# First key products of a cross-attention layer: weight split first, the four leading products ahead of the third transpose

## The chip, the cores and the metric

The kernel runs on 1 core of one Trainium2 chip. The metric is the device time of one execution in microseconds (us). The kernel before takes 252.59 us (median of 3 runs, 252.51 to 252.63).

## The reference, cut to what matters

The layer takes 128 latent rows `x` (128x256), cross-attends to a context of 2048 rows of 128 elements, then runs a gated mixer and a mixture of 16 experts, all in float32. The change touches the beginning of the cross-attention:

```
xn = layernorm(x)                      # 128x256
q = (xn @ Wq) -> 16 heads of 128;  k = (ctx @ Wk) -> 16 heads of 128;  v = (ctx @ Wv)
q = rmsnorm(q, gq);  k = rmsnorm(k, gk)      # over each head's 128 elements
attn = softmax(q k^T / sqrt(128));  x = x + (attn v) @ Wo
```

The keys themselves are needed only for their norms (the scores are taken from `ctx` and a product of Wk with q), but they are computed in full: 16 tiles of 128 context rows by 4 groups of 512 columns of Wk.

## The kernel before, in words

There is no scheduler: each engine's program is written out by hand, and semaphores alone order the engines against each other. Every engine issues in the order in which its code stands.

Products that need float32 accuracy are made from two halves each: `hi`, the operand rounded to the matmul's float32r, and `lo`, the rest. `three_passes` (L506 to L509) is hi x hi, hi x lo, lo x hi, three matmuls into one bank.

The beginning runs as follows, with the names that matter:

- SP loads `ctx` in four chunks (semaphores `ld_ctx[0..3]`), each of them four tiles of 128 context rows, then `x`, `Wq`, the rest of `Wk` and more. ACT loads the first 512 columns of `Wk` (`ld_wk[0]`).
- PE: a matrix `ident` comes from POOL, `keep_warm(WARM[0])` runs five products of it that nobody uses, and `turn_ctx(n)` turns chunk n (four 128x128 transposes) into `pre_bank[n % 2]`, which is bank 6 for even n and bank 7 for odd n. A turn may write its bank only when chunk n-2 has left it (`pre_a` counts ACT's copies, `pre_v` DVE's).
- ACT: `ctx_half(n)` copies the turned chunk into `ctxT_hi`; `wk_half(0)` makes `wk_hi` from the loaded Wk.
- DVE: `ctx_low(n)` makes `ctxT_lo` from the same bank minus `ctxT_hi`; `wk_low(0)` makes `wk_lo`.
- PE: `k_unit(s)` computes key tiles 2s and 2s+1 (K0, K1, ...) with `three_passes` into banks 0 to 3 in turn. Even tiles are squared and summed by ACT (L918, `k_sq`), odd ones go through DVE's `bn_stats` (L1098, `k_bn`); PE waits for these counts before it writes a bank again.
- DVE also computes the layer norm of `x`: statistics (L1016, L1017), the variance `var` (L1021), POOL's `inv_root` (L330, the power -0.5, `rstd`), and `xn` (L1025). PE turns `xn` (the XN turn), ACT copies it out, and the q products (L549) follow.
- POOL splits `ctx` untransposed for a much later stage: `ctx_hi` (L450, one input) and `ctx_lo` (L453, two inputs) for each of four chunks, with `inv_root` between the second and the third. Then it refines the inverse norms of q (`newton`) and of the keys.

Slots: the main loop of each engine runs over s; `turn_ctx(3)`, `ctx_half(3)` and `ctx_low(3)` stand in slot 1, the XN turn in slot 3, the q products in slots 4 to 7.

Of the kernel before, what the change touches and what calls it, by code (L numbers as in the profile page):

```python
# [29 lines left out]
P = 128  # L30
# [3 lines left out]
def perceiver_layer(nc, x, ctx, Wq, Wk, Wv, Wo, gq, gk, gamma, beta, W_in, W_out, dt, router_w,  # L34
# [8 lines left out]
    BANK = 512  # L43
# [22 lines left out]

    R_TURN = 5
    V_AT = 4
    WARM = (5, 1)

    E_AT = (SLOTS - 4, SLOTS - 1)
    WK_AT = (4, 6, 16)
# [11 lines left out]
    ctxT_hi = at("ctxT_hi", [C, NKEY], 16, F32R)  # L84
# [150 lines left out]
    def k_home(n):  # L235

        return k_bank[n % 4 if n < 2 * EARLY else n % 2]
# [65 lines left out]
    with block:  # L303
# [21 lines left out]
        def inv_root(pool, n, i):  # L325

            if n == 0:
                pool.wait_ge(mhalf_made, 1)
            pool.wait_ge(var_ready, n + 1)
            pool.tensor_tensor(out=rstd[:, i:i + 1], in0=var[:, i:i + 1], in1=mhalf[0:T, :],  # L330
                               op=ALU.pow).then_inc(rstd_ready, 1)
# [108 lines left out]
        @block.gpsimd  # L440
        def _(pool):
            pool.memset(ident[:, :], 0.0).then_inc(ident_made, 1)
            pool.wait_ge(ident_made, 1)
            pool.affine_select(out=ident[:, :], in_=ident[:, :], compare_op=ALU.not_equal, fill=1.0, base=0,
                               pattern=[[-1, P]], channel_multiplier=1).then_inc(ident_made, 1)
            pool.memset(mhalf[:, :], -0.5).then_inc(mhalf_made, 1)
            for i in range(4):
                pool.wait_ge(ld_ctx[i], 16)
                t0, t1 = 4 * i, 4 * i + 4
                pool.tensor_scalar(out=ctx_hi[:, t0:t1, :], in0=ctx_sb[:, t0:t1, :], scalar1=1.0, scalar2=0.0,  # L450
                                   op0=ALU.mult, op1=ALU.add).then_inc(ctx_hi_done, 1)
                pool.wait_ge(ctx_hi_done, i + 1)
                pool.tensor_tensor(out=ctx_lo[:, t0:t1, :], in0=ctx_sb[:, t0:t1, :],  # L453
                                   in1=ctx_hi[:, t0:t1, :].bitcast(F32), op=ALU.subtract).then_inc(ctx_lo_done, 1)
                if i == 1:
                    inv_root(pool, 0, 0)
            newton(pool, rq[:, :], qsq[:, :], ta[:, 0:H], 0, rq_ready)
            for g in range(G):
                mean_squares(pool, g)
                pool.wait_ge(kv_ready, g + 1)  # L460
                key_norms(pool, g)
                pool.wait_ge(rk_ready, g + 1)
            pool.wait_ge(k_done, G * KT)
            pool.memset(before[:, :, :], 1.0).then_inc(before_made, 1)
            pool.wait_ge(before_made, 1)
            pool.affine_select(out=before[:, :, :], in_=before[:, :, :], compare_op=ALU.is_gt, fill=0.0, base=0,
                               pattern=[[1, E], [-1, E]], channel_multiplier=0).then_inc(before_made, 1)
            inv_root(pool, 1, 1)
            inv_root(pool, 2, 0)
            inv_root(pool, 3, 0)  # L470
            pool.tensor_scalar(out=x2[:, :], in0=x2s[:, :], scalar1=float(DM), scalar2=0.0, op0=ALU.mult,
                               op1=ALU.add).then_inc(x2_ready, 1)
# [3 lines left out]
        def _(pe):  # L476
# [22 lines left out]
            def turn_ctx(n):  # L499
                pe.wait_ge(ld_ctx[n], 16)  # L500
                turn(CTX0 + n, [turned(ctx_sb[:, 4 * n + i, :]) for i in range(4)])

            for n in range(3):
                turn_ctx(n)

            def three_passes(dst, w_hi, w_lo, m_hi, m_lo):  # L506
                nc.tensor.matmul(dst, w_hi, m_hi, start=True, stop=False)  # L507
# [3 lines left out]
            def k_unit(s):  # L511
                g = s // UNITS
                for t in (2 * (s % UNITS), 2 * (s % UNITS) + 1):
                    n = KT * g + t
                    if k_before(n) > 0:
                        pe.wait_ge((k_sq, k_bn)[t % 2], k_before(n))
                    if g == G - 1 and t == 2 * R_TURN:
                        pe.wait_ge(rkT_ready, g)
                    if t == 0:
                        pe.wait_ge(wk_lo_done, g + 1)  # L520
                        pe.wait_ge(wk_hi_done, g + 1)
                    if g == 0 and t % 4 == 0:
                        pe.wait_ge(pre_v, t // 4 + 1)
                        pe.wait_ge(pre_a, t // 4 + 1)
                    c0 = slice(t * P, t * P + P)
                    w0 = slice(g * BANK, g * BANK + BANK)
                    three_passes(k_home(n)[:, :], ctxT_hi[:, c0], ctxT_lo[:, c0],
                                 wk_hi[:, w0], wk_lo[:, w0]).then_inc(k_done, 1)

# [262 lines left out]
        def _(act):  # L792
# [7 lines left out]
            def ctx_half(i):  # L800
                act.wait_ge(pre_t, i + 1)
                nc.scalar.activation(ctxT_hi[:, i * BANK:i * BANK + BANK], pre_bank[i % 2][:, :],
                                     ACT.Copy).then_inc(pre_a, 1)

            ctx_half(0)
            wk_half(0)
            ctx_half(1)
            ctx_half(2)

# [188 lines left out]
        def _(dve):  # L998
# [38 lines left out]
            def ctx_low(i):  # L1037
# [2 lines left out]
                nc.vector.tensor_tensor(out=ctxT_lo[:, c0], in0=pre_bank[i % 2][:, :],  # L1040
                                        in1=ctxT_hi[:, c0].bitcast(F32), op=ALU.subtract).then_inc(pre_v, 1)

            ctx_low(0)
            wk_low(0)
            ctx_low(1)
            ctx_low(2)

# [274 lines left out]
```

## Time and profile before

| | |
|---|---|
| median of the runs | 252.59 us |
| the profiled execution's own time | 251.81 us |
| its span | 250.1 us |
| PE busy | 240.8 us, 96% |
| DVE, ACT, POOL busy | 178.5, 163.4, 38.2 us |
| granted TensorE clock | 1.00 |
| share of PE in the chain that ended last | 85% |

The profile is of one execution. It gives start and duration of each instruction, and for each idle stretch of an engine what ended it. The chain that ended last is followed back from the final instruction: at each step to whatever released it. Matmul records overlap, since a matmul's end is modelled and the next one starts before it; the distance from start to start is what one costs on PE. In this kernel that is about 0.23 us for 512 columns.

### The profile page before, as it was taken

To read this page: it belongs to the slowest core of one execution; us is meant where nothing else is said; L and a number is where in the kernel's file an instruction comes from. 1 tells how busy PE (TensorE), PEld (TensorE's weight loads), DVE (VectorE), ACT (ScalarE), POOL (GpSimd) and SP (SyncE) were. 2 spreads that over 40 slices of the span, in tenths; PEclk is the share of its full clock that TensorE was granted. 3 is DMA by queue.
4 is the path that set the end of the run, shared out by engine and by line. 5 is a ranking of instruction groups with operands and counts; after the bars stand their busy time and mean duration, and the time that the engine had idled before them with its cause. 6 is when DMAs were issued, how large, how long until landed. Compare 5 with 4: busy or idle time off the path is not lost.

```text
span 250.1 us, 4112 instructions
## 1 busy us (share of the span) xinstructions
PE 240.8 (96%) x1271; PEld 197.8 (79%) x1271; DVE 178.5 (71%) x486; ACT 163.4 (65%) x495; POOL 38.2 (15%) x110
## 2 busy tenths in 40 slices
PE   6899999999999999999999999999999978999995
PEld 5666868788888888888888888888888865888884
DVE  0975685788887877876875978848557769886631
ACT  2867987678678568466662576539555766886522
POOL 3730374233025000116000000000000012000000
PEclk9999999999999999999999999999999999999999
DMA  6999400845544404314444244019997920000000
GB/s 195 406 378 349 128 0 7 338 157 180 173 172 168 169 5 170 101 67 169 170 134 164 85 170 168 1 16 369 380 357 212 336 102 0 0 0 3 3 0 21
DMA packets 21349, 37.64 MB, mean 151 GB/s; under 512 B 2368, under 2 KB 17744, under 8 KB 18896
## 3 DMA queue, kind: packets, MB, share of 16 engines
q1 hardware_dynamic: 21184, 37.13, 43.2%
q10 hardware_dynamic: 144, 0.26, 0.3%
q8 instruction: 10, 0.16, 0.3%
q14 instruction: 11, 0.09, 0.1%
HBM read 37.12 MB, written 0.26 MB: 150 GB/s over the span
## 4 chain that ended last, share of the span: by engine, by line
PE 85%; DVE 6%; POOL 4%; issue 2%; DMA 1%; ACT 1%; DVEq 0%; POOLq 0%; ACTq 0%
PE bank L612 11%; PE bank L507 10%; PE bank L509 10%; PE bank L508 10%; PE bank L632 6%; PE bank L630 6%; PE bank L631 6%; PE bank L778 5%; PE bank L549 3%; PE bank L749 3%; PE bank L751 3%; PE bank L750 3%; PE bank L671 2%; DMA ctx_sb<-in_ctx 1%; PE bank L489 1%
## 5 line engine op out<-in xcount | busy, mean ns | idle before, releaser
L899 ACT ACTIVATE pT_hi<-bank 128x512 fp32r<-128x512 f32 x63 | 37.2, 595 | 38.6 <-PE bank L612 38.6
L1159 DVE TENSOR_TENSOR pT_lo<-bank,pT_hi 128x512 fp32r<-128x512 f32 x63 | 43.4, 690 | 24.0 <-ACT pT_hi L899 23.2
L1115 DVE CUSTOM_DVE_ANT_0 prob<-bank,rbc 128x512 f32<-128x512 f32 x64 | 43.1, 684 | 1.6
L918 ACT ACTIVATE bank<-bank 128x128 f32<-128x128 f32 x128 | 34.2, 269 | 13.5 <-PE bank L509 13.2
L612 PE MATMUL bank<-ident,prob 128*128 128x128 f32 x256 | 38.4, 272 | 0.0
L612 PEld LDWEIGHTS bank<-ident,prob 128*128 128x128 f32 x256 | 31.5, 140 | 8.2 <-DVE pT_lo L1159 0.4
L1098 DVE BATCH_NORM_STATS2 bn<-bank 128x6 f32<-128x128 f32 x128 | 28.3, 284 | 10.8 <-PE bank L509 10.7
L630 PE MATMUL bank<-pT_hi,ctx_hi 128*128 128x512 f32 (+1 forms) x65 | 30.5, 469 | 0.0
L851 ACT ACTIVATE prob<-prob,nmax 128x2048 f32<-128x2048 f32 x15 | 30.0, 1999 | 0.0
L507 PE MATMUL bank<-wk_hi,ctxT_hi 128*128 128x512 f32 x64 | 27.6, 431 | 0.0
L507 PE MATMUL bank<-ctxT_hi,u_hi 128*128 128x512 f32 x64 | 25.6, 400 | 0.0
L632 PE MATMUL bank<-pT_lo,ctx_hi 128*128 128x512 f32 (+1 forms) x65 | 25.5, 392 | 0.0
L631 PE MATMUL bank<-pT_hi,ctx_lo 128*128 128x512 f32 (+1 forms) x65 | 25.3, 389 | 0.0
L509 PE MATMUL bank<-ctxT_hi,u_lo 128*128 128x512 f32 x64 | 25.2, 394 | 0.0
L509 PE MATMUL bank<-wk_hi,ctxT_lo 128*128 128x512 f32 x64 | 25.1, 393 | 0.0
L508 PE MATMUL bank<-wk_lo,ctxT_hi 128*128 128x512 f32 x64 | 25.0, 391 | 0.0
L508 PE MATMUL bank<-ctxT_lo,u_hi 128*128 128x512 f32 x64 | 24.9, 389 | 0.0
L918 ACT ACTIVATION_READ_ACCUMULATOR bank<-bank 128x1 f32 x128 | 24.5, 191 | 0.0
L1147 DVE TENSOR_TENSOR gu_lo<-guw,gu_hi 128x896 fp32r<-128x896 f32 x16 | 17.4, 1085 | 1.8 <-ACT gu_hi L887 1.7
L330 POOL TENSOR_TENSOR rstd<-var,mhalf 128x1 f32<-128x1 f32 x4 | 2.2, 553 | 93.1 <-DVE var L1021 93.1
L887 ACT ACTIVATE gu_hi<-guw 128x896 fp32r<-128x896 f32 x16 | 15.2, 956 | 0.0
L507 PEld LDWEIGHTS bank<-wk_hi,ctxT_hi 128*128 128x128 f32 x64 | 12.1, 188 | 3.5 <-issue 1.0
(172 smaller groups left out, 425.2 us busy)
## 6 DMA issues: line engine op xcount, KB each, us to landing
rbc<-rk_rows SPq DMA_DIRECT2D x16, 1024.0 KB, 4.8
dww<-in_L_ffn_down_proj SPq DMA_DIRECT2D x2, 1792.0 KB, 13.1
guw<-in_L_ffn_gate_proj SPq DMA_DIRECT2D x4, 672.0 KB, 5.7
guw<-in_L_ffn_up_proj SPq DMA_DIRECT2D x4, 672.0 KB, 7.0
wq_sb<-in_L_xattn_Wq SPq DMA_DIRECT2D x1, 2048.0 KB, 10.5
wo<-in_L_xattn_Wo SPq DMA_DIRECT2D x1, 2048.0 KB, 17.9
ctx_sb<-in_ctx SPq DMA_DIRECT2D x4, 256.0 KB, 4.7
wv<-in_L_xattn_Wv SPq DMA_DIRECT2D x1, 1024.0 KB, 12.5
```

The lines of the kernel that those rows point to most:

```text
L507: nc.tensor.matmul(dst, w_hi, m_hi, start=True, stop=False)
L508: nc.tensor.matmul(dst, w_hi, m_lo, start=False, stop=False)
L509: return nc.tensor.matmul(dst, w_lo, m_hi, start=False, stop=True)
L612: last = nc.tensor.transpose(t_home(m, j), prob[g % 2][:, j, kt * P:kt * P + P], ident[:, :])
L630: nc.tensor.matmul(dst, ctx_hi[:, kt, :], hi, start=(kt == 0), stop=False)
L631: nc.tensor.matmul(dst, ctx_lo[:, kt, :], hi, start=False, stop=False)
L632: last = nc.tensor.matmul(dst, ctx_hi[:, kt, :], lo, start=False, stop=(kt == KT - 1 and n == len(parts) - 1))
L851: nc.scalar.activation(row, row, ACT.Exp, bias=nmax[:, h:h + 1], accum_out=psum_[:, h:h + 1]).then_inc(p_ready, 1)
L899: nc.scalar.activation(pT_hi[:, m % PT, :], t_bank[m % 2][:, :], ACT.Copy).then_inc(hi_done, 1)
L918: last = nc.scalar.activation(kj, kj, ACT.Square, accum_out=ssq[:, g, j, t:t + 1])
L1115: nc.vector.tensor_tensor_reduce(out=prob[g % 2][:, j, c0], in0=s_bank[n % 3][:, :], in1=rbc[h % 2][:, c0], scale=1.0, scalar=-3.0e38, op0 ...
L1159: nc.vector.tensor_tensor(out=pT_lo[:, m % PT, :], in0=t_bank[m % 2][:, :], in1=pT_hi[:, m % PT, :].bitcast(F32), op=ALU.subtract).then_in ...
```

## The change

What it does:

1. ACT runs `wk_half(0)` before `ctx_half(0)`, and DVE `wk_low(0)` before `ctx_low(0)`.
2. PE: after the turns of chunks 0 and 1 it issues the hi x hi product of key tiles K0 to K3 (banks 0 to 3), having waited for `wk_hi_done` and `pre_a` of chunk 0. Only then comes the turn of chunk 2. In `k_unit` the first four tiles have just their two remaining passes.
3. POOL: `inv_root(pool, 0, 0)` stands before the four splits of `ctx` and no longer between the second and the third.
4. `WARM[0]` is 6, not 5.

```diff
-    WARM = (5, 1)
+    WARM = (6, 1)
@@ gpsimd
             pool.memset(mhalf[:, :], -0.5).then_inc(mhalf_made, 1)
+            inv_root(pool, 0, 0)
             for i in range(4):
...
-                if i == 1:
-                    inv_root(pool, 0, 0)
@@ tensor
-            for n in range(3):
+            for n in range(2):
                 turn_ctx(n)
+            pe.wait_ge(wk_hi_done, 1)
+            pe.wait_ge(pre_a, 1)
+            for t in range(4):
+                nc.tensor.matmul(k_home(t)[:, :], ctxT_hi[:, P * t:P * t + P], wk_hi[:, 0:BANK], start=True, stop=False)
+            turn_ctx(2)
@@ k_unit
+                    if n < 4:
+                        nc.tensor.matmul(k_home(n)[:, :], ctxT_hi[:, c0], wk_lo[:, w0], start=False, stop=False)
+                        nc.tensor.matmul(k_home(n)[:, :], ctxT_lo[:, c0], wk_hi[:, w0], start=False,
+                                         stop=True).then_inc(k_done, 1)
+                        continue
@@ scalar
+            wk_half(0)
             ctx_half(0)
-            wk_half(0)
@@ vector
+            wk_low(0)
             ctx_low(0)
-            wk_low(0)
```

PE, from the second turn on, before: the turn of chunk 2 (the one that waits for ld_ctx2) stands ahead of every key product. Bank 6 is the turn's, banks 0 and 1 are the key tiles'.

```order
L489 MATMUL bank7<-ident_117,ctx_sb_76 128x128 [waits ld_ctx1]
L489 MATMUL bank7<-ident_117,ctx_sb_76 128x128 x3
L489 MATMUL bank6<-ident_117,ctx_sb_76 128x128 [waits pre_v,pre_a,ld_ctx2]
L489 MATMUL bank6<-ident_117,ctx_sb_76 128x128 x3
L507 MATMUL bank0<-wk_hi_53,ctxT_hi_51 128x512 [waits pre_v,pre_a,wk_hi_done,wk_lo_done]
L508 MATMUL bank0<-wk_lo_54,ctxT_hi_51 128x512
L509 MATMUL bank0<-wk_hi_53,ctxT_lo_52 128x512
```

PE, the same place, after:

```order
L488 MATMUL bank7<-ident_117,ctx_sb_76 128x128 [waits ld_ctx1]
L488 MATMUL bank7<-ident_117,ctx_sb_76 128x128 x3
L507 MATMUL bank0<-wk_hi_53,ctxT_hi_51 128x512 [waits pre_a,wk_hi_done]
L507 MATMUL bank1<-wk_hi_53,ctxT_hi_51 128x512
L507 MATMUL bank2<-wk_hi_53,ctxT_hi_51 128x512
L507 MATMUL bank3<-wk_hi_53,ctxT_hi_51 128x512
L488 MATMUL bank6<-ident_117,ctx_sb_76 128x128 [waits pre_v,pre_a,ld_ctx2]
L488 MATMUL bank6<-ident_117,ctx_sb_76 128x128 x3
L532 MATMUL bank0<-wk_lo_54,ctxT_hi_51 128x512 [waits pre_v,pre_a,wk_hi_done,wk_lo_done]
L533 MATMUL bank0<-wk_hi_53,ctxT_lo_52 128x512
```

Four 512-column products now stand between the turn of chunk 1 and the turn of chunk 2; the remaining passes of K0 keep their place behind that turn.

POOL, from the making of `mhalf` to the first Newton step, before: the power that gives `rstd` (L330) stands behind two splits.

```order
L446 MEMSET mhalf_135 128x1
L450 TENSOR_SCALAR ctx_hi_49<-ctx_sb_76 128x512 [waits ld_ctx0]
L453 TENSOR_TENSOR ctx_lo_50<-ctx_sb_76,ctx_hi_49 128x512 [waits ctx_hi_done]
L450 TENSOR_SCALAR ctx_hi_49<-ctx_sb_76 128x512 [waits ld_ctx1]
L453 TENSOR_TENSOR ctx_lo_50<-ctx_sb_76,ctx_hi_49 128x512 [waits ctx_hi_done]
L330 TENSOR_TENSOR rstd_133<-var_134,mhalf_135 128x1 [waits var_ready,mhalf_made]
L450 TENSOR_SCALAR ctx_hi_49<-ctx_sb_76 128x512 [waits ld_ctx2]
L453 TENSOR_TENSOR ctx_lo_50<-ctx_sb_76,ctx_hi_49 128x512 [waits ctx_hi_done]
```

POOL, the same place, after:

```order
L446 MEMSET mhalf_135 128x1
L330 TENSOR_TENSOR rstd_133<-var_134,mhalf_135 128x1 [waits var_ready,mhalf_made]
L451 TENSOR_SCALAR ctx_hi_49<-ctx_sb_76 128x512 [waits ld_ctx0]
L454 TENSOR_TENSOR ctx_lo_50<-ctx_sb_76,ctx_hi_49 128x512 [waits ctx_hi_done]
L451 TENSOR_SCALAR ctx_hi_49<-ctx_sb_76 128x512 [waits ld_ctx1]
L454 TENSOR_TENSOR ctx_lo_50<-ctx_sb_76,ctx_hi_49 128x512 [waits ctx_hi_done]
```

All four splits now stand behind the power; in both orders one `ctx_hi` and one `ctx_lo` follow directly on it.

## Rows read from the trace of the kernel before

**Rows 1.** Chain that ended last, 5.7 to 13.3 us: start us, us, what.

```profile
5.73 0.61 ACT ctxT_hi L802
...
6.36 0.70 DVE ctxT_lo L1040
7.06 0.14 issue
...
9.92 0.80 DVE bn L1098 x4
10.72 0.59 DVE ctxT_lo L1040
11.31 1.46 DVE xn L1025
...
12.81 0.44 PE bank L489 x2
```

**Rows 2.** Timeline of PE: start us, us, engine, line, what [idle before].

```profile
1.59 2.50 PE L494 MATMUL bank<-ident 128*128 128x128 f32 x10 [1.59 <-POOL ident L444]
4.58 1.81 PE L489 MATMUL bank<-ident,ctx_sb 128*128 128x128 f32 x8 [0.49 <-DMA ctx_sb<-in_ctx]
7.19 0.63 PE L489 MATMUL bank<-ident,ctx_sb 128*128 128x128 f32 x4 [0.80 <-DVE ctxT_lo L1040]
7.76 0.50 PE L507 MATMUL bank<-wk_hi,ctxT_hi 128*128 128x512 f32 x1
8.11 0.40 PE L508 MATMUL bank<-wk_lo,ctxT_hi 128*128 128x512 f32 x1
...
9.05 0.40 PE L509 MATMUL bank<-wk_hi,ctxT_lo 128*128 128x512 f32 x1
9.29 0.60 PE L489 MATMUL bank<-ident,ctx_sb 128*128 128x128 f32 x4
```

**Rows 3.** Timeline of ACT, the same columns (ACTq is its queue).

```profile
0.80 0.41 ACTq L793 DMA_DIRECT2D wk_sb<-in_L_xattn_Wk  x1
...
6.22 0.62 ACT L797 ACTIVATE wk_hi<-wk_sb 128x512 fp32r<-128x512 f32 x1
```

**Rows 4.** Line L793, the transfer of Wk's first part: from issue to landing.

```profile
DMA to landing us min/median/max: 3.9/3.9/3.9
```

**Rows 5.** Timeline of DVE, the same columns as of PE.

```profile
8.49 0.69 DVE L1040 TENSOR_TENSOR ctxT_lo<-bank,ctxT_hi 128x512 fp32r<-128x512 f32 x1 [0.18 <-ACT ctxT_hi L802]
...
16.26 0.69 DVE L1034 TENSOR_TENSOR wk_lo<-wk_sb,wk_hi 128x512 fp32r<-128x512 f32 x1 [0.69 <-ACT wk_hi L797]
```

**Rows 6.** Timeline of POOL, the same columns.

```profile
10.07 0.56 POOL L330 TENSOR_TENSOR rstd<-var,mhalf 128x1 f32<-128x1 f32 x1 [1.21 <-DVE var L1021]
10.61 0.62 POOL L450 TENSOR_SCALAR ctx_hi<-ctx_sb 128x512 fp32r<-128x512 f32 x1
11.31 1.29 POOL L453 TENSOR_TENSOR ctx_lo<-ctx_sb,ctx_hi 128x512 fp32r<-128x512 f32 x1
...
28.64 0.21 POOL L420 TENSOR_TENSOR ta<-rq 128x16 f32<-128x16 f32 x1 [14.04 <-DVE rq L1011]
```

**Rows 7.** Line L1025 elsewhere: duration ns min/median/max, first and last start, form.

```profile
L1025 DVE TENSOR_SCALAR xn<-x,mv,rstd x1: 414/414/414, 200.9 to 200.9; 128x256 f32<-128x256 f32 x1
```

**Rows 8.** Timeline around 20 us: last square of q's first bank (ACT), third q product (PE).

```profile
18.51 0.22 ACT L830 ACTIVATION_READ_ACCUMULATOR junk_a<-bank 128x1 f32 x1
...
20.70 0.59 PE L549 MATMUL bank<-wq_sb,xnT 128*128 128x512 f32 x1
```

**Rows 9.** Wq: issue on SP's queue (timeline) and KB, us to landing (DMA issues).

```profile
3.11 0.45 SPq L340 DMA_DIRECT2D wq_sb<-in_L_xattn_Wq  x1
...
wq_sb<-in_L_xattn_Wq SPq DMA_DIRECT2D x1, 2048.0 KB, 10.5
```

**Rows 10.** Line L489, starts from 4.5 to 6.45 us: columns as in rows 7.

```profile
L489 PE MATMUL bank<-ident,ctx_sb x8: 273/421/473, 4.6 to 6.1; 128*128 128x128 f32 x8
```

**Rows 11.** PE's waits over the whole span, the longest after its first instruction: us in total, times, longest us.

```profile
PE bank L489 <- DVE ctxT_lo L1040: 0.8, 1, 0.8
```

## The prediction, made before the changed kernel ran

> **What bounds the kernel now.** I read the page first: PE is busy for 96% of the span and makes up 85% of the chain that ended last, so nearly everywhere a shift of PE's work is a shift of the end. The change touches only the first 15 us, and there the chain view shows another picture [rows 1]: up to 12.8 us it is hardly PE's. It goes through ACT's ctxT_hi of chunk 0, DVE's ctxT_lo (which frees bank 6), the turn of chunk 2, ACT and DVE again, then without a break through DVE's statistics, K1's bn_stats, ctxT_lo of chunk 3 and xn, and only with the XN turn at 12.81 does it come to PE, to stay there. The reader is to see two things. First, the turn of chunk 2 is in this chain and the key products K0 to K5 are not: they run from 7.76 us on beside DVE's work. Second, what follows the XN turn hangs on it. So the question is one: when does the XN turn start, and what does the change do to the steps ahead of it?
>
> **ACT and DVE, the weight split first.** Wk's first part is issued at 0.80 us [rows 3] and takes 3.9 us to land [rows 4], so it is there at 4.7. ACT's wk_hi (0.62 us, [rows 3]) then runs from about 4.75 to 5.37, before ACT's first ctxT_hi at 5.73 [rows 1], which waits for PE as before. DVE's wk_lo (0.69 us, [rows 5]) runs from about 5.4 to 6.1, before ctxT_lo of chunk 0 at 6.36. Both moves therefore cost nothing. What hides them is the wait for PE's turns: 0.36 us of it is left on ACT and about 0.26 on DVE. If Wk landed 0.4 us later, each further tenth would go onto the chain. The steps of chunk 1 on both engines move up, but nobody in the chain waits for them: DVE's third ctxT_lo starts at 8.49 after 0.18 us of idle [rows 5], because its ACT step is late and not because DVE is busy.
>
> **PE, the four products ahead of the turn.** They need wk_hi (5.37) and ctxT_hi of chunk 0. The latter ends at 5.73 + 0.61 = 6.34, so the first can start at about 6.39, when PE's turns are just done (4.58 + 1.81); before, PE was idle from there for 0.80 us [rows 2]. What four such products take, I read from K0 and K1 [rows 2]: the first of a stretch takes 0.35 us from start to start (7.76 to 8.11), the next four take 0.235 each (8.11 to 9.05), and the last before a turn 0.24 (9.05 to 9.29). Four: 0.35 + 3 x 0.235 = 1.05 us, so the turn of chunk 2 starts at 6.39 + 1.05 = 7.44. Before, it started at 7.19: it had no work in front, waited for DVE's ctxT_lo (end 7.06) and took 0.14 to start [rows 1]. Behind a running stream a turn takes 0.60 and not 0.63 us (the one at 9.29). It ends at 8.04 instead of 7.82: **0.22 us later**, and it is in the chain. The gap was 0.80 us, and the work put into it is 1.05. The lower bound: without any start-up, 6.36 + 4 x 0.235 + 0.60 = 7.90, +0.08. I take 0.22, since the start-up of 0.35 stands in a row of this very kind of product after this very kind of turn. The upper end is the third rival's.
>
> What the products save: four steps of about 0.235 between 7.76 and 11 us, some 0.35 us at K0's end and 0.7 at K3's, despite the later turn. Who waits for that? ACT's squares of K0 stand behind ctxT_hi of chunk 2, which is 0.22 later, so they hardly move. DVE's bn_stats of K1 stands behind the variance, at 9.92 [rows 1], and K1 was complete at 9.05 + 0.40 = 9.45: DVE is the late one. K5 waits for that bn_stats to free bank 1, as before. So PE's saving ends up as idle before the XN turn, of about 1.2 us (K5 done at 11.7 or so). It is worth nothing by itself.
>
> **DVE's stretch to xn.** All of it follows ctxT_lo of chunk 2, so it starts 0.22 later and keeps its lengths: xn ends at 12.99 and no longer at 12.77, the XN turn goes from 12.81 to 13.03, and PE's whole stream after it goes with it.
>
> **POOL.** xn takes 1.46 us in the chain [rows 1]; the same line, of the same form, takes 0.41 at 200.9 us [rows 7]. In the first case POOL's ctx_lo runs from 11.31 to 12.60 [rows 6] and xn ends 0.17 after it: xn stands blocked for the whole of one POOL instruction, 1.05 us. One could hope that moving the split away from the front changes this. It doesn't by itself: POOL had waited 1.21 us for the variance [rows 6], so the power isn't any earlier, and in both orders one ctx_hi (0.62) and one ctx_lo (1.29) follow it. From the variance's end at 9.92, POOL takes until 11.31 to reach ctx_lo, and DVE takes 0.80 + 0.59, until 11.31 as well, to reach xn. Both distances are the same in the new order. I take the stall as unchanged.
>
> The Trainium skill (SBUF — State Buffer, Who interferes with whom) says that VectorE in a two-port mode and GpSimd take a shared pair of ports as an exclusive lock, and that the order of issue decides who blocks. The trace agrees that one blocks fully; by that rule a few hundredths of a us would decide here, which is the second rival.
>
> The other side of POOL's move: the splits, four pairs of about 2.0 us, run from about 10.8 to 18.9 us, where before the last of them ended at 14.60 (28.64 - 14.04, [rows 6]). wk_lo of the second Wk part, two inputs from SBUF at 16.26 [rows 5], then meets them. As xn shows, the wait is at most one POOL instruction, 1.3 us. ACT's squares of q's first bank follow DVE's copy of it and ended at 18.73; PE's third q product, which needs them, started at 20.70 [rows 8]. 1.97 us of slack against 1.3: hidden, cost nothing, and without that cover it would be up to 1.3 us. Newton's steps start at 28.64, 10 us behind the splits. What the move buys: wk_lo at 5.4 finds POOL idle, where in the old order ctx_lo of chunk 0 (1.29 us) would run and could block it in the same way.
>
> **The sixth warm product.** Ten instructions take 2.50 us from 1.59 [rows 2]; one product is two of them, about 0.42 us more than before. It ends at about 4.51, ahead of the turn at 4.58. Cost nothing, at most 0.05.
>
> **The sum**, on the profiled execution's 251.81 us: 0 (weight split) + 0.22 (turn of chunk 2) + 0 (xn's stall, POOL) + 0 (warm product) = 252.03. The median of the runs stands 0.78 above the profiled time, so 252.81, rounded 252.8, or +0.09%. A measurement of this kernel can tell about 0.2% (0.5 us) from no change, so this counts as the same.
>
> **Rivals.** The forecast, **the turn's delay passes through**, with its bounds of +0.08 and +0.4 (turn 0.22, Wk or the warm product 0.2 more): 252.6 to 253.0. For it: DVE's stretch is unbroken and its start moves with the turn.
>
> Second, **xn goes ahead of POOL's ctx_lo.** The two meet within a hundredth of a us at 11.31. If DVE is first, xn takes 0.41 and not 1.46: -1.05, with +0.22 it is -0.83, and PE, done with K5 by 11.7, can follow at about 12.2. The q products need Wq, landed at 3.11 + 10.5 = 13.6 [rows 9]; they started some 1.8 us behind the XN turn, so at 13.8 or later, and the gain passes. 252.59 - 0.83 = 251.76, some 251.8. For it: the tie, and that both engines do it in a new neighbourhood. Against it: both follow the same variance at the same distances, and the three runs of before lie within 0.12 us, so the order is a stable one there. It decides at a shift of a few hundredths.
>
> Third, the slower side: **PE's slow level reaches into the four products.** The eight transposes of chunks 0 and 1 took 421 ns at the median and 273 for the fastest, the last at 6.1 us [rows 10]; I read this as the change from the lower level (1.2 GHz) to the upper (2.4), though the granted clock reads 1.00 for the whole span. The products start at 6.39. If the rise came after them, each would take twice its 0.235, four of them 0.94 more, all on the chain: 252.81 + 0.94 = 253.75. It decides as soon as the rise comes over 0.3 us later than in the profiled execution. The idle of 1.2 us before the XN turn is a second place where the level could fall; after its first product PE was never idle for more than 0.8 us in one piece [rows 11].
>
> Fourth, **nothing reaches the end**: DVE has slack after all and start-ups swallow the turn's delay; 252.6. It lies in the forecast's own range.
>
> **Chances.** Forecast and fourth together 0.63; second 0.20; third 0.10; 0.07 for others (Wk lands late, the splits hold DVE for longer than one instruction, or ctx_lo happens to be shorter for xn). The predicted time is the forecast's, 252.8, with a range of its own from 252.5 to 253.1. With the second case the range is 251.6 to 253.1, which holds 0.83. Faster by over 0.2%: the second and some of the others, 0.23. Slower by over 0.2%: the third and the rest of the others, 0.14. Within 0.2%: 0.63.
>
> **What would show it.** In the new profile: the first product at about 6.4 and the turn of chunk 2 at 7.44; ACT's third ctxT_hi at 8.08; the variance's end at 10.14; xn again 1.4 to 1.5 us long, ending with POOL's first ctx_lo; PE idle for about 1.2 us before the XN turn at 13.03. A short xn (0.4 us) means the second rival, products 0.4 us apart the third. If the turn of chunk 2 starts no later than 7.2, my reading of the gap is wrong. wk_lo of Wk's second part should be longer than 0.69 without a wait of PE at 20.7; if PE waits there, I have mis-sized POOL's hold.

## The result and the profile after

| | before | after |
|---|---|---|
| median of the runs | 252.61 us (252.51 to 253.13, 6 runs) | 251.70 us (251.55 to 251.95, 6 runs) |
| ratio | 1 | 0.996, 95% interval 0.9944 to 0.9977 |
| profiled execution's own time | 251.81 us | 251.55 us |
| its span | 250.1 us | 249.8 us |

The changed kernel is faster by 0.9 us, 0.4%, where 252.8 us and no measurable change were forecast. Two things in this table don't fit together, and they are the subject of what follows: the medians differ by 0.9 us, the two profiled executions by 0.26.

PE from its warm products on, in the profile after (start us, us, engine, line, what, idle before); it answers to [rows 2]:

```profile
1.57 2.93 PE L493 MATMUL bank<-ident 128*128 128x128 f32 x12 [1.57 <-POOL ident L444]
4.79 1.70 PE L488 MATMUL bank<-ident,ctx_sb 128*128 128x128 f32 x8 [0.29 <-DMA ctx_sb<-in_ctx]
6.52 1.16 PE L507 MATMUL bank<-wk_hi,ctxT_hi 128*128 128x512 f32 x4
7.52 0.60 PE L488 MATMUL bank<-ident,ctx_sb 128*128 128x128 f32 x4
7.87 0.48 PE L532 MATMUL bank<-wk_lo,ctxT_hi 128*128 128x512 f32 x1
...
11.98 0.44 PE L488 MATMUL bank<-ident,xn 128*128 128x128 f32 x2
```

The four products take 1.00 us of PE and the turn of chunk 2 starts at 7.52. But the XN turn starts at 11.98 and not at 13.03. The reason is on DVE and POOL, the same columns, answering to [rows 5] and [rows 6]:

```profile
8.78 0.69 DVE L1049 TENSOR_TENSOR ctxT_lo<-bank,ctxT_hi 128x512 fp32r<-128x512 f32 x1 [0.94 <-ACT ctxT_hi L811]
...
11.52 0.41 DVE L1034 TENSOR_SCALAR xn<-x_sb,mv,rstd 128x256 f32<-128x256 f32 x1
...
16.16 1.35 DVE L1043 TENSOR_TENSOR wk_lo<-wk_sb,wk_hi 128x512 fp32r<-128x512 f32 x1 [1.42 <-ACT wk_hi L806]
```

```profile
10.37 0.56 POOL L330 TENSOR_TENSOR rstd<-var,mhalf 128x1 f32<-128x1 f32 x1 [8.81 <-DVE var L1030]
10.91 0.62 POOL L451 TENSOR_SCALAR ctx_hi<-ctx_sb 128x512 fp32r<-128x512 f32 x1
11.61 1.45 POOL L454 TENSOR_TENSOR ctx_lo<-ctx_sb,ctx_hi 128x512 fp32r<-128x512 f32 x1
...
15.67 1.29 POOL L454 TENSOR_TENSOR ctx_lo<-ctx_sb,ctx_hi 128x512 fp32r<-128x512 f32 x1
```

The same instruction in the profile before:

```profile
11.22 1.53 DVE L1025 TENSOR_SCALAR xn<-x_sb,mv,rstd 128x256 f32<-128x256 f32 x1
```

xn takes 0.41 us, not 1.53 (1.46 as a step of the chain), and this time POOL's ctx_lo is the longer one, 1.45 against 1.29. It is what the second rival described: DVE went first. The XN turn is 0.83 us earlier than in the profile before (12.81). That rival gave 0.83 as well, but the match to the hundredth is luck: chunk 0's turn started 0.21 us later (4.79 against 4.58), the turn of chunk 2 lost 0.12 us to the products and not 0.22, and xn became shorter by 1.12 us and not by 1.05.

The 0.83 does not reach the end. The chain that ended last (start us, us, what), where it passes from the transfer of Wk's second part over ACT and DVE to q's squares, and later to POOL's first Newton step:

```profile
3.80 11.67 DMA wk_sb<-in_L_xattn_Wk
...
15.50 0.64 ACT wk_hi L806
...
16.16 1.35 DVE wk_lo L1043
17.51 0.61 DVE q_sb L1071
...
28.42 0.23 POOL ta L420
```

Newton's first step stood at 28.64 before [rows 6] and stands at 28.42: 0.22 is left. A second part of Wk that lands at 15.47 and a wk_lo that POOL's ctx_lo holds up (1.35 instead of 0.69) have become the bound between the XN turn and 28 us. So in the two profiles the change is worth about a quarter of a us. The other 0.65 us of the medians is in neither.

### The profile page after: what moved, and what is told of

It reads as the page before. It is cut to its first block, busy times and chain, and to the rows that moved or that the text cites. A ratio compares the mean times of both kernels' runs of the same rounds, so it can differ in the third digit from the quotient of the medians.

```text
span 249.8 us, 4117 instructions
## 1 busy us (share of the span) xinstructions
PE 241.2 (97%) x1273; PEld 197.7 (79%) x1273; DVE 177.9 (71%) x486; ACT 162.9 (65%) x495; POOL 38.4 (15%) x110
## 4 chain that ended last, share of the span: by engine, by line
PE 79%; DMA 5%; DVE 5%; POOL 4%; ACT 4%; issue 2%; SPq 1%; DVEq 0%; ACTq 0%; POOLq 0%
PE bank L621 11%; PE bank L511 10%; PE bank L513 9%; PE bank L512 9%; PE bank L641 6%; PE bank L639 6%; PE bank L640 6%; PE bank L787 5%; DMA wk_sb<-in_L_xattn_Wk 5%; PE bank L758 3%; PE bank L759 3%; PE bank L760 3%; PE bank L680 2%; ACT junk_a L839 2%; PE bank L779 1%
## 5 line engine op out<-in xcount | busy, mean ns | idle before, releaser
L927 ACT ACTIVATE bank<-bank 128x128 f32<-128x128 f32 x128 | 34.2, 270 | 12.8 <-PE bank L513 12.6
L511 PE MATMUL bank<-wk_hi,ctxT_hi 128*128 128x512 f32 x60 | 26.0, 434 | 0.4 <-ACT bank L927 0.4
L513 PE MATMUL bank<-wk_hi,ctxT_lo 128*128 128x512 f32 x60 | 23.5, 392 | 0.0
L512 PE MATMUL bank<-wk_lo,ctxT_hi 128*128 128x512 f32 x60 | 23.4, 391 | 0.0
L330 POOL TENSOR_TENSOR rstd<-var,mhalf 128x1 f32<-128x1 f32 x4 | 2.2, 553 | 100.7 <-DVE var L1030 100.7
L787 PE MATMUL bank<-dww,actT 128*128 128x256 f32 x56 | 14.7, 383 | 0.0
```

The lines of the kernel that those rows point to most:

```text
L512: nc.tensor.matmul(dst, w_hi, m_lo, start=False, stop=False)
L513: return nc.tensor.matmul(dst, w_lo, m_hi, start=False, stop=True)
L927: last = nc.scalar.activation(kj, kj, ACT.Square, accum_out=ssq[:, g, j, t:t + 1])
```

## The experiments

Four theories, by the letters that the expectations use:

- **A**: xn's place against POOL's ctx_lo made the gain.
- **B**: the new order of PE's products made it.
- **C**: TensorE's rise from the lower to the upper level comes late in some executions and early in others, and the change makes the early ones more frequent (formed after the first set).
- **D**: as C, but it is the four products, which fill PE's idle, that do it.

All executions below count in one way: as early if under 252.1 us, as late if not. No execution of the kernel before in any set lies between 251.97 and 252.28. This counts by time and not by clock, so anything else that costs time counts as late too. Each set has its own chip and its own runs of the kernel before.

### First set: a control, xn freed, xn forced, the splits held back

The kernel before once more, without an edit.

> The kernel before, unchanged, as a control, since its runs (252.5 to 253.1) lie 0.7 us and more above its profiled execution (251.81) and the changed kernel's do not. Theory A (xn's place against POOL's ctx_lo made the gain): xn is again blocked, 1.4 to 1.5 us long, and the time is the same as before, ratio 1.000. Theory B (the gain lies in the order of PE's products): the same here. If this profile is again near 251.8 with xn at 1.5, the rest of the 0.9 us lies outside what one profile shows; if it comes out at 252.5 its trace should show where the other 0.7 us is.

Measured: 252.63 us median (251.22 to 253.84, 12 runs), ratio 0.9993 (0.9971 to 1.0016). Its profiled execution took 253.72 us, and its PE rows are another beginning than [rows 2]:

```profile
1.59 2.50 PE L494 MATMUL bank<-ident 128*128 128x128 f32 x10 [1.59 <-POOL ident L444]
4.73 1.97 PE L489 MATMUL bank<-ident,ctx_sb 128*128 128x128 f32 x8 [0.65 <-DMA ctx_sb<-in_ctx]
...
9.52 0.63 PE L507 MATMUL bank<-wk_hi,ctxT_hi 128*128 128x512 f32 x1
9.95 0.63 PE L508 MATMUL bank<-wk_lo,ctxT_hi 128*128 128x512 f32 x1
...
12.51 0.43 PE L509 MATMUL bank<-wk_hi,ctxT_lo 128*128 128x512 f32 x1
12.78 0.40 PE L507 MATMUL bank<-wk_hi,ctxT_hi 128*128 128x512 f32 x1
...
14.85 0.38 PE L489 MATMUL bank<-ident,xn 128*128 128x128 f32 x2
```

Up to 12.5 us the products stand 0.43 us apart and last 0.63, then 0.23 apart and 0.40. That is the lower level of TensorE until 12.5 us, where the first profile had it until about 6. The mean granted clock of the span reads 0.999 and doesn't show it. The spacing does, and so does the clock record that the trace keeps: it begins at the rise, at 12.58 us here and at 6.10 us in the first profile. PE is now the bound from 7.4 us on: the XN turn follows PE's own work at 14.85, although xn was ready at 13.94. Against the first profile: XN turn +2.04 us, span +1.9. So executions of one and the same kernel differ in what bounds them, and the 251.81 on which the forecast was summed was of the rarer kind: over all sets 28 of its 151 executions were early (median 251.7), 123 late (median 253.0).

The kernel before, with POOL's third split behind xn:

```diff
                 if i == 1:
                     inv_root(pool, 0, 0)
+                    pool.wait_ge(ln_ready, 1)
```

> The kernel before, only POOL's third and fourth split wait until xn is written. Theory A: xn falls from 1.5 to 0.41 us, the XN turn moves from 12.81 to about 11.75, and the kernel is faster by about what the change brought, 0.4 us or more of the 0.9 (ratio 0.996 to 0.998), without any of the change's moves on PE, ACT or DVE. Theory B: xn is short but the time stays within 0.2 us of before.

Measured: 252.53 us (251.18 to 253.21), ratio 0.9988 (0.9969 to 1.0008), 2 of 12 early. xn is short (0.40 us), and the median doesn't move. The profiled execution was late: XN turn at 14.37 behind PE's own products. A's forecast of 0.996 to 0.998 failed. This is against A as the cause of the medians: where PE is late, xn has slack.

The changed kernel, with xn behind POOL's first ctx_lo:

```diff
                     dve.wait_ge(rstd_ready, 1)
+                    dve.wait_ge(ctx_lo_done, 1)
```

> The changed kernel, with xn made to wait for POOL's first ctx_lo, so that it stands behind it as in the profile before. Theory A: the XN turn goes from 11.98 to about 13.1 and the gain is gone, 252.6 to 252.9. Theory B: the order of the products keeps most of the gain, 251.7 to 252.1.

Measured: 252.59 us (252.07 to 255.63), ratio 1.002 (0.9991 to 1.0048). The XN turn stands at 13.20 after 1.63 us of PE idle, in a profile (252.19 us) whose level rose at 4.5 us. Its lower edge is 252.07 against 250.9 to 251.6 for the changed kernel's three sets. So the stall is worth about a us when it is there; A is right on the size and wrong on the frequency. Three executions of this run, 253.90, 253.97 and 255.63, have a granted clock of 0.993; what that is comes behind the table below. Only one of the 18 profiles, the very first, shows xn blocked for a whole POOL instruction; in the others it took 0.40 to 1.28 us.

The changed kernel, with POOL's splits held back:

```diff
             for i in range(4):
+                if i == 0:
+                    pool.wait_ge(ln_ready, 1)
+                if i == 2:
+                    pool.wait_ge(wk_lo_done, 2)
                 pool.wait_ge(ld_ctx[i], 16)
```

> The changed kernel, POOL's splits held back: the first two until xn is written, the last two until the second part of wk_lo is written (16.9 us). In the profile after, wk_lo of that part took 1.35 us against 0.69, and PE's 0.83 us at the XN turn shrank to 0.22 at POOL's first Newton step. Theory A with this give-back: wk_lo falls to 0.69, the Newton step moves from 28.42 to 27.8, and the time falls by up to 0.6 us against the changed kernel, to 251.1 to 251.3. If the give-back has another cause (Wk's landing at 15.5, ACT's squares), it stays at 251.6 to 251.8.

Measured: 251.11 us (251.00 to 251.82, 6 runs), ratio 0.994 (0.9918 to 0.9962), 6 of 6 early. The rows on DVE and of the first Newton step on POOL:

```profile
16.01 0.69 DVE L1047 TENSOR_TENSOR wk_lo<-wk_sb,wk_hi 128x512 fp32r<-128x512 f32 x1 [1.21 <-ACT wk_hi L810]
```

```profile
27.85 0.21 POOL L420 TENSOR_TENSOR ta<-rq 128x16 f32<-128x16 f32 x1 [7.13 <-DVE rq L1024]
```

wk_lo is back at 0.69, Newton's first step 0.57 us earlier, the span 249.3 instead of 249.8. Between these two profiles the give-back was POOL's in the main (0.66 us of wk_lo, beside a landing of Wk's second part that came 0.15 us earlier); with it gone the whole 0.8 us of the XN turn arrives at 28 us. The third set has a case in which the landing alone takes it back.

### Second set: the parts of the change, one by one

The kernel before with `WARM = (6, 1)` and nothing else:

> The kernel before with the sixth warm product and nothing else of the change. Theory C (the clock level): in two of the three profiles of kernels with five warm products the 512-column products still run at twice their spacing until 11 and 12.5 us, in none of the three with six; so six products alone take away most of the slow beginnings: the profile shows products 0.24 us apart from 8 us on, the runs no longer spread from 251.2 to 253.8, and the median falls by 0.4 to 0.8 us. Theory A (xn's place against POOL): the median stays within 0.2 us of before.

Measured: 251.52 us (251.29 to 253.17), ratio **0.9956 (0.9930 to 0.9983)**, 7 of 12 early; the runs of the kernel before beside it had 7 of 34, median 253.13. One number of the change gives all of its gain, as far as 12 runs tell. A median of two groups jumps when the share of one passes a half; by their means the two kernels differ by 0.83 us (252.03 against 252.86), and the three runs of the changed kernel differ from their partners by 0.88 to 1.12. The executions still fall in two groups, 251.29 to 251.53 and 252.53 to 253.17, and its profiled one was late (rise at 10.5 us). Chunk 0 landed late there too: PE waited 0.38 us for it in spite of the sixth product, and 0.15 more for chunk 1:

```profile
1.59 2.93 PE L494 MATMUL bank<-ident 128*128 128x128 f32 x12 [1.59 <-POOL ident L444]
4.90 1.11 PE L489 MATMUL bank<-ident,ctx_sb 128*128 128x128 f32 x4 [0.38 <-DMA ctx_sb<-in_ctx]
6.16 1.12 PE L489 MATMUL bank<-ident,ctx_sb 128*128 128x128 f32 x4 [0.15 <-DMA ctx_sb<-in_ctx]
...
9.68 0.63 PE L507 MATMUL bank<-wk_hi,ctxT_hi 128*128 128x512 f32 x1
```

The changed kernel with `WARM = (5, 1)`:

> The changed kernel with five warm products. Theory C in its plain form: the slow beginnings are back, runs spread by 2 us, median 252.2 to 252.8. Theory D (the four products, which fill PE's idle at 6.4 us, do the same as the warm product): the median stays at 251.6 to 251.9 with a narrow spread. Theory A: 251.7 too.

Measured: 252.18 us (251.40 to 253.17), ratio 0.9974 (0.9951 to 0.9997), 4 of 12 early. But the late ones are milder than those of before: seven of the eight at 252.16 to 252.46. The products don't make the rise early (its profile has them 0.43 us apart); they give PE work to do at 6.7 us in its lower level that it would else have to do after 8 us, when in a late execution PE is the bound. D as stated fails: its 251.6 to 251.9 with a narrow spread didn't come. B has a part in late executions. Whether the products also make the early ones more frequent is taken up behind the table.

The changed kernel without the four products ahead:

```diff
-            for n in range(2):
+            for n in range(3):
                 turn_ctx(n)
-            pe.wait_ge(wk_hi_done, 1)
-            pe.wait_ge(pre_a, 1)
-            for t in range(4):
-                nc.tensor.matmul(k_home(t)[:, :], ctxT_hi[:, P * t:P * t + P], wk_hi[:, 0:BANK], start=True, stop=False)
-            turn_ctx(2)
@@ k_unit
-                    if n < 4:
...
```

> The changed kernel with PE's order of before: no products ahead of the turn of chunk 2, the weight split first, POOL's move and the sixth warm product kept. Theory C: as the changed kernel, and by my forecast of the turn (+0.22 us for the products) even a little faster, 251.4 to 251.7. Theory D: the spread is back, 252.2 or more.

Measured: 251.62 us (251.04 to 252.89), ratio 0.995 (0.9927 to 0.9973), 10 of 12 early. The products can be left out without a loss that these runs show.

The changed kernel with POOL's old order (the power between the second and third split):

> The changed kernel with POOL's order of before: the power for rstd stands between the second and third split. wk_lo at 5.4 us then meets ctx_lo of chunk 0 (1.3 us) and ends up to 1 us later, which holds DVE's two ctxT_lo: the turn of chunk 2 at 7.5 to 7.9 us, so 0 to 0.5 us on the path to the XN turn. On the other side wk_lo of the second part is free of POOL (0.7 and not 1.35 us), worth up to 0.6 us. Theories A and C alike: 251.5 to 252.2; a spread as with the changed kernel.

Measured: 251.42 us (251.26 to 253.22, 10 runs), ratio 0.9945 (0.9918 to 0.9972), 9 of 10 early. The wait that POOL's move avoids is real, DVE's first wk_lo:

```profile
5.40 1.71 DVE L1044 TENSOR_TENSOR wk_lo<-wk_sb,wk_hi 128x512 fp32r<-128x512 f32 x1 [5.40 <-ACT wk_hi L807]
```

```profile
5.30 1.27 POOL L453 TENSOR_TENSOR ctx_lo<-ctx_sb,ctx_hi 128x512 fp32r<-128x512 f32 x1
```

wk_lo takes 1.71 us: POOL's ctx_lo of chunk 0 ends at 6.57, and wk_lo's own 0.69 us follow from about there. The XN turn moves to 12.36. But wk_lo of the second part is 0.69 again and Newton starts at 28.16. What the move saves at 5 us it gives back at 16.

### Third set: idle filled, one more product

The changed kernel again:

> The changed kernel again, as the control of this set. The executions of the kernel before fall in two groups, about 251.3 to 252.0 and 252.3 to 254.2, and most are in the later one; the changed kernel's six were all between 251.55 and 251.95. Theory C (how often TensorE's rise to the upper level comes late): again nearly all executions at 251.5 to 252.0, so that its gain over before is one of the share of slow beginnings; against the fastest executions of before it is 0.1 to 0.3 us slower. Theory A (xn's place): the two kernels differ by the same amount in the fast group too.

Measured: 251.64 us (251.13 to 252.55), ratio 0.995 (0.9932 to 0.9968), 11 of 12 early with median 251.60; the early ones of before on this chip (4 of 35) have 251.47. Its profile has the XN turn at 11.98, as the first one of the changed kernel, but Wk's second part landed 0.72 us later (ACT's wk_hi starts at 16.22 and not 15.50). wk_lo met no ctx_lo, and Newton's first step stood as late all the same:

```profile
16.88 0.69 DVE L1043 TENSOR_TENSOR wk_lo<-wk_sb,wk_hi 128x512 fp32r<-128x512 f32 x1 [2.15 <-ACT wk_hi L806]
```

```profile
28.52 0.21 POOL L420 TENSOR_TENSOR ta<-rq 128x16 f32<-128x16 f32 x1 [9.12 <-DVE rq L1020]
```

So POOL's hold is one of the things that take the 0.83 us back, and the landing of the weights is another.

PE's old order and the splits held back (the two diffs above together):

> The changed kernel with PE's old order (no products ahead of the turn of chunk 2) and POOL's splits held back until xn, and the last two until the second part of wk_lo, are written. The turn of chunk 2 is no longer behind the products (0.22 us by my forecast) and the second part's wk_lo takes 0.7: 250.9 to 251.1 in the early-rise executions. Theory C: some executions (1 to 4 of 12) at 252 or more, since PE's idle at 6.4 us is back. If the four products cost nothing on the path, it is no faster than with them: 251.1.

Measured: 251.49 us (251.04 to 253.47), ratio 0.9966 (0.9938 to 0.9993), 7 of 12 early. The early ones have a median of 251.32, so the four products cost nothing here that can be seen, and five late ones lie at 252.9 to 253.5 (the last of them at a granted clock of 0.993): more than the C forecast of 1 to 4.

Splits held back and `WARM = (7, 1)`:

> The changed kernel with the splits held back (251.11 with six) and a seventh warm product. Theory C: the idle ahead of chunk 0's turn is closed, no execution above 251.5; but the seventh ends at 4.9 us in the lower level, 0.1 to 0.4 us behind chunk 0's landing, and that goes onto the path: 251.2 to 251.5. If idle ahead of the turn does not matter: the same 0.1 to 0.4 later and as many outliers.

Measured: 251.29 us (250.83 to 253.28), ratio 0.9956 (0.9929 to 0.9984), 9 of 12 early. The forecast of no execution above 251.5 missed. But all three late ones have a granted clock of 0.993, which no execution of the kernel before has, so they may be late for another reason than the others. The median is in the range that was expected (251.2 to 251.5), and no cost of the seventh product shows: the early ones have a median of 251.16, and the fastest execution of the study is among them.

The kernel before, with two unused products in PE's idle behind the turn of chunk 1:

```diff
             for n in range(3):
+                if n == 2:
+                    keep_warm(2, ident[:, :], bank[4])
                 turn_ctx(n)
```

> The kernel before with five warm products ahead as before, and two more between the turn of chunk 1 and that of chunk 2, where the changed kernel has its four products. Nobody uses their result. Theory C with the filled gap: the share of executions under 252 rises from about 1 in 4 to over half, median 251.5 to 252.2, though nothing of the key products is done earlier. If only useful products help: as before, 252.6 to 253.2 and 1 in 4.

Measured: 252.62 us (251.43 to 253.84), ratio 0.9983 (0.9957 to 1.0009), 5 of 12 early, where the kernel before beside it had 4 of 35. C's forecast of over half and a median of 251.5 to 252.2 missed; the median is where it would be if only useful products helped. But the median says little here, and twelve runs tell a share of 5 neither from no effect nor from that of the sixth product (7 of 12); three of the seven late ones have a granted clock of 0.993.

### Fourth set: fewer warm products, and the best version beside the changed kernel

Splits held back, again, and the changed kernel as its partner:

> The changed kernel with POOL's splits held back, again, beside the changed kernel on the same chip. In the profiles its first Newton step came 0.57 us sooner (27.85 against 28.42), so in executions with an early rise it should be 0.5 us faster than the changed kernel: 251.0 to 251.2 against 251.6, with a similar share of late ones (0 to 2 of 12). If the 251.11 came from the chip of that day, the two are level.

> The changed kernel, as the partner of the run with the held-back splits and of the two below. Theory C: 10 to 12 of 12 executions under 252.1, median 251.6.

Measured: with the splits held back 251.48 us (250.99 to 253.12), ratio 0.9956 (0.9935 to 0.9976), 10 of 12 early with median 251.40; the changed kernel 251.83 us (250.90 to 252.97), ratio 0.9965 (0.9946 to 0.9984), 9 of 12 early with median 251.74. The difference of 0.35 us points the way that was expected, but the intervals overlap widely. The changed kernel's profile of this set is a late one, with the same marks as the control's: the products 0.43 us apart until 10.6 us, the XN turn at 13.88 behind PE's own work, the span 251.0. Chunk 0's turn started at 4.97.

```profile
4.97 2.32 PE L488 MATMUL bank<-ident,ctx_sb 128*128 128x128 f32 x8 [0.47 <-DMA ctx_sb<-in_ctx]
6.94 2.05 PE L507 MATMUL bank<-wk_hi,ctxT_hi 128*128 128x512 f32 x4
8.80 1.05 PE L488 MATMUL bank<-ident,ctx_sb 128*128 128x128 f32 x4
...
10.51 0.55 PE L532 MATMUL bank<-wk_lo,ctxT_hi 128*128 128x512 f32 x1
10.89 0.40 PE L533 MATMUL bank<-wk_hi,ctxT_lo 128*128 128x512 f32 x1
```

The kernel before with `WARM = (3, 1)`:

> The kernel before with three warm products instead of five, so that PE is idle for about 1.3 us ahead of chunk 0's turn and not 0.5. Theory C: hardly any execution under 252.1 (0 or 1 of 12, before has 17 of 104), median 252.8 to 253.3. If the number of warm products has nothing to do with it: 1 in 6 under 252.1 and a median of 252.6 to 252.9.

Measured: 252.73 us (252.18 to 253.53), ratio 1.0005 (0.9987 to 1.0023), 0 of 12 early. PE was idle for 1.51 us ahead of chunk 0's turn. The ratio hardly moves, since most executions of before are late anyway; what is gone are the early ones. At the share of before, 28 of 151, twelve executions without an early one come about by chance once in 12 times, so this is a hint only.

The changed kernel without the products and with five warm ones, so that the weight split and POOL's move are left:

> The changed kernel without the four products ahead and with five warm products: what is left are the weight split first and POOL's move. Theory C: these two don't fill PE's idle, so the share under 252.1 is that of before, 1 to 4 of 12, median 252.3 to 252.9. If they are the cause, 9 or more of 12 and 251.6.

Measured: 252.68 us (251.38 to 253.65), ratio 1.0006 (0.9983 to 1.0029), 2 of 12 early. These two parts alone do nothing that 12 runs show.

Put together, without the version whose xn is forced to wait:

| warm products | kernels | early |
|---|---|---|
| 3 | before | 0 of 12 |
| 5 | before, all sets | 28 of 151 |
| 5 | xn freed; filled idle; weight split and POOL's move; the changed kernel | 2, 5, 2, 4 of 12 |
| 6 | before | 7 of 12 |
| 6 | the changed kernel, three sets | 26 of 30 |
| 6 | it without products; with POOL's old order | 10 of 12, 9 of 10 |
| 6 | it with splits held back, two sets; and without products | 16 of 18, 7 of 12 |
| 7 | splits held back | 9 of 12 |

Two things in the list of executions go beyond theory C.

**The four products.** With six warm products, the kernels with the four products ahead (xn forced left out) are early in 51 of 58 executions, those without them in 24 of 36 (7, 10 and 7 of 12). If the products did nothing, a difference of this size would come about by chance in 2 of 100 cases (Fisher's exact test). The chips and the other edits differ, and the products also make late executions milder, which alone can move some below 252.1. So a part of the products in the share of early executions is neither shown nor excluded.

**A granted clock of 0.993.** 13 executions have it, all at 252.95 us or more: three with xn forced, one with POOL's old order, five with the splits held back (one of them without the products), three with the filled idle, one of the changed kernel. All are kernels with more than five warm products or with the filled idle, 13 of their 130 executions; the other 199 have none. The late executions that were profiled read 0.999 to 1.00. If the clock was at its lower level while 0.993 lacks from 1, that is about 3.5 us of the span (an estimate: 0.007 x 252 us, doubled). No profile caught one, so where the clock was low, and whether it is a price of the longer warm-up, stays open.

**The time of the rise and the time of the execution.** 14 of the 18 profiles have a clock record:

| kernel | rise, us | time, us |
|---|---|---|
| before | 6.10 | 251.81 |
| before, again | 12.58 | 253.72 |
| before, six warm | 10.49 | 252.90 |
| before, three warm | 10.28 | 252.73 |
| before, idle filled | 9.96 | 252.72 |
| five warm, weight split and POOL's move | 9.28 | 252.20 |
| changed, five warm | 10.05 | 252.46 |
| changed | 5.43 | 251.55 |
| changed, POOL's old order | 5.94 | 251.41 |
| changed, without products | 4.90 | 251.73 |
| changed, splits held back, two profiles | 6.77, 7.01 | 251.00, 251.34 |
| the same without products | 5.43 | 251.04 |
| changed, xn forced | 4.52 | 252.19 |

Up to 7 us the rise doesn't order the times (the 252.19 has its forced stall); from 9 us on every profiled execution is late, and without the products the later the rise, the later the end. So "late" is a range more than one second value. The four others follow the same pattern by their spacing: about 11 us and 253.17 (xn freed), 10.6 and 252.78 (changed, third set of runs), before 7 and 251.60 (changed, again), before 7 and 251.52 (seven warm).

## Why the prediction was wrong, point by point

- **The sixth warm product.** "Cost nothing, at most 0.05." Its cost was right (in the profile after, PE still waited 0.29 us for chunk 0 behind it), and its worth was not in the sum at all. This is the step that failed. The two runs in which it is the only difference on PE show it: before with six against before (ratio 0.9956), and without products five against six (1.0006 and 0.995, 2 and 10 of 12 early). What they showed in place of nothing is 0.4 to 0.5%, by more executions whose clock rises before the key products and not after 9 us.
- **The sum on the profile and the fixed 0.78 us to the median.** The forecast carried the profiled execution's time over to the median by a constant. The 0.78 was itself the sign: the profile was of an early execution, the median of late ones. The change moved the median by moving executions from one group to the other, and such a term has no row in a single trace. The three runs of before within 0.12 us were read as a sign of a stable order; they were three late executions that happened to lie close, in a kernel whose executions spread from 251.22 to 254.17.
- **The third rival** had the mechanism (a level that rises late reaches into the key products), on the wrong side: I looked for it in the changed kernel, at 0.10, and it was the usual state of the kernel before. It does occur in the changed kernel too: in its late profile the four products took 1.86 us instead of 1.00, close to the rival's 0.94 more, and with what followed at the lower level the span was 1.2 us longer (251.0 against 249.8).
- **The turn of chunk 2.** +0.22 us was forecast. Counted from the start of chunk 0's turn, which the landing sets and which came 0.21 us later, it is 2.73 us after and 2.61 before: +0.12. The four products took 1.00 us, not 1.05. The sign and the smallness were right, and among early executions the changed kernel is indeed no faster: 251.60 against 251.47 on one chip, 251.74 against 251.75 on another.
- **xn's stall unchanged.** Wrong in the profile after: DVE went first, the second rival, with its 0.83 us. The distances from the variance were the same to 0.01 us in both profiles, as written, and in both the record of xn begins 0.09 us ahead of ctx_lo's (11.22 and 11.31, 11.52 and 11.61). The order still came out the other way; what decides is not in the trace. Freed on purpose in the kernel before, it moved the median by nothing that shows, so it isn't the cause of the measured gain.
- **POOL's later splits, "hidden, cost nothing".** The wait was sized right, 0.66 us of at most 1.3. The cover was sized against PE's third q product alone. The chain went another way, over ACT's later squares of q to POOL's Newton steps, and with Wk's landing it took back 0.6 of the 0.83 us. In the forecast case, with the XN turn at 13.03, it would not have shown; the nearest profile bears this out: that of the weight split and POOL's move with five warm products has the XN turn at 13.21 and wk_lo at 1.35 us, and its Newton step follows 15.82 us behind the turn, as it did in the profile before (15.83).
- **Weight split first: nothing.** Borne out: together with POOL's move and nothing else, 2 of 12 early and 1.0006; wk_hi at 4.95, wk_lo at 5.61, both before they were needed.
- **PE's idle ahead of the XN turn.** Forecast 1.2 us; since xn came early there was next to none.

## What to carry to other kernels

Where the median of the runs stands clear of the profiled execution's time, take more profiles before summing anything: two executions of the same program can have different bounds. Compare shares or means beside the medians, and keep the granted clock of each execution. A unit that does unused work while it waits for the first data is a part of the critical path in its effect, though no chain shows it, and it deserves a term of its own with the share of executions it moves. And a step moved beside others on a shared engine (POOL's splits here) should be followed through each place where it now meets a two-input instruction, to the end of the consumer chain, not to its first consumer.

## What the runs showed of the hardware

- **TensorE's level at the start of a program varies from execution to execution.** In the 18 profiles it rose between 4.5 and 12.6 us. With three or five warm products six of the seven profiles rise at 9 us or later (the exception, at 6.1, is the first); with six or seven, nine of the eleven rise by 7.0. In the two late ones of these chunk 0's turn starts last of the eleven, at 4.90 and 4.97 us, with PE idle for 0.38 and 0.47 us ahead of it; two cases are a hint, no proof. In the lower level (1.2 GHz) 512 columns cost 0.43 us, in the upper (2.4 GHz) 0.23. The mean granted clock of the span, 0.999 to 1.00, doesn't tell them apart. The Trainium skill (TensorE: Matmul & The Clock Gate, Part 1: The HAM clock gate) says that the throttled state is the default and activity releases it, with a transition that varies by about 500 ns from run to run. The trace agrees that the level starts low and that the rise varies, but here by far more: 8 us between the profiles, 6.5 of them between two executions of the same kernel. The Trainium skill says this of sustained matmul activity, and PE here is idle for 0.3 to 1.5 us at a time between its first products; for this kernel the measurement decides.
- **A late rise costs what PE's bound makes of it.** In the kernel before it is 1.3 us between the medians of early and late executions (251.7 and 253.0), and 1.9 us between its two profiles with rises at 6.10 and 12.58: PE, which in an early execution has slack ahead of the XN turn, becomes the bound from 7.4 us on.
- **VectorE and GpSimd block each other, both ways, until the other's running instruction is over.** xn took 1.53 us instead of 0.41, and wk_lo 1.71 and 1.35 instead of 0.69, behind POOL; POOL's ctx_lo took 1.45 instead of 1.29 behind xn. Which one goes first can change between two programs whose distances agree to 0.01 us.

What stays open: why some executions with six warm products are late (7 of 12 early in the kernel before, 26 of 30 in the changed one, which 12 runs don't separate from each other), what the executions with a granted clock of 0.993 are, whether the four products or a filled idle add to the share of early executions, and whether the held-back splits are truly faster than the changed kernel (251.11 and 251.48 us against 251.64 and 251.83).
